# First attention: two key tiles weighed back to back in every second step

## What was changed

The weighing of a step of odd number moves from two steps behind its scores to one step behind, next to the weighing of the step before it. Even steps then have two weighings, odd ones none.

```diff
     for g, s in every:
         before, s2 = divmod(g * STEPS + s - BEHIND, STEPS)
-        sums = [("V", before, s2)] if before >= 0 else []
+        sums = [("V", before, s2), ("V", before, s2 + 1)] if before >= 0 and s2 % 2 == 0 else []
         units = [("S",) + u for u in runs[g, s]]
```

## The program it belongs to

```python
x = x + attn_a(layernorm(x))      # 32 heads of 8, 8 key/value heads, rope, causal
x = x + ffn(layernorm(x))         # silu(gate) * up, 256 -> 1024 -> 256
x = x + attn_b(layernorm(x))      # 16 heads of 16, biases, causal
x = x + ffn(layernorm(x))
# attn_a:
scores = einsum('bhqd,bhkd->bhqk', q, k) / sqrt(hd)
weight = softmax(where(causal, scores, -inf), axis=-1)
out = einsum('bhqk,bhkd->bhqd', weight, v).transpose(0, 2, 1, 3).reshape(B, N, D) @ wo
```

## The kernel as it stood

| | us |
|---|---|
| time, median of 3 runs | 505.5 (504.82 to 511.57) |
| the profiled execution's own time | 503.73 |
| its span on the slowest core | 501.7 |
| TensorE busy | 439.9 (88%) |
| VectorE busy | 347.1 (69%) |
| ScalarE busy | 265.5 (53%) |
| GpSimd busy | 83.8 (17%) |

### Its profile

The page is one execution under the profiler, slowest core; times in us unless marked ns, Lnnn a source line. Parts: engine busy times, 40 slices in busy tenths (PEclk is TensorE's granted clock), DMA queues, the critical chain, the costliest instruction groups (busy, mean ns, idle before and its releaser), DMA issues.

```text
span 501.7 us, 8705 instructions; the slowest of 8 cores (496.2 to 501.7 us)
## 1 busy us (share of the span) xinstructions
PE 439.9 (88%) x2976; PEld 241.1 (48%) x2976; DVE 347.1 (69%) x1129; ACT 265.5 (53%) x420; POOL 83.8 (17%) x113
## 2 busy tenths in 40 slices
PE   0785768899999999999999899989998996898687
PEld 0442222233333333333333246769876874555487
DVE  2676887999899999999898025463362569676433
ACT  2473414466676666767577775440555324356432
POOL 9500020032241504123230311200000000000000
PEclk9996587999999999999999999999999999799979
DMA  6324200102010020202000000000000000000000
GB/s 175 94 84 121 62 3 23 40 2 79 6 62 25 23 61 23 63 1 64 21 4 0 3 1 1 1 0 1 0 0 2 1 2 0 0 3 2 1 1 22
DMA packets 16603, 13.57 MB, mean 27 GB/s; under 512 B 3888, under 2 KB 15152, under 8 KB 16560
## 3 DMA queue, kind: packets, MB, share of 16 engines
q1 hardware_dynamic: 15248, 12.56, 8.8%
q10 hardware_dynamic: 1312, 0.46, 0.3%
HBM read 10.46 MB, written 2.36 MB: 26 GB/s over the span
## 4 chain that ended last, share of the span: by engine, by line
PE 62%; DVE 18%; issue 8%; ACT 6%; DMA 5%; SPq 1%; ACTq 0%; DVEq 0%
PE PS L1482 16%; PE PS L1389 12%; PE PS L1356 9%; PE PS L1373 9%; DVE mx L989 6%; DVE masked L983 3%; DMA w_qkv_a<-in_w_qkv_a 2%; PE PS L1397 2%; PE PS L1555 2%; PE PS L1645 1%; DVE neg_m L1008 1%; PE PS L1631 1%; PE PS L1585 1%; DVE mx_b L1159 1%; ACT work L721 1%
## 5 line engine op out<-in xcount | busy, mean ns | idle before, releaser
L721 ACT ACTIVATE work<-PS 128x1024 f32<-128x1024 f32 (+1 forms) x192 | 146.8, 811 | 84.4 <-PE PS L1373 83.2
L983 DVE CUSTOM_DVE_ANT_0 masked<-PS,mask_wide 128x128 bf16<-128x128 f32 (+3 forms) x256 | 112.8, 485 | 14.9 <-PE PS L1356 13.3
L1356 PE MATMUL PS<-KT,QT 96*128 96x512 bf16 (+3 forms) x384 | 110.8, 349 | 8.0 <-DVE mx L989 3.3
L1373 PE MATMUL PS<-QT,KT 128*128 128x512 bf16 (+3 forms) x384 | 93.6, 335 | 3.1 <-ACT work L721 1.8
L989 DVE TENSOR_REDUCE mx<-PS 128x1 f32<-128x512 f32 x128 | 83.1, 683 | 7.5 <-PE PS L1356 7.3
L1389 PE MATMUL PS<-work,V 128*32 128x512 f32 (+3 forms) x768 | 82.4, 502 | 0.6 <-POOL work L611 0.2
L611 POOL TENSOR_SCALAR_AFFINE_SELECT work<-work 128x512 f32<-128x512 f32 x64 | 40.7, 635 | 223.0 <-ACT work L721 223.0
L1356 PEld LDWEIGHTS PS<-KT,QT 96*128 96x128 bf16 x384 | 32.4, 100 | 89.1 <-DVE mx L983 39.1
L1373 PEld LDWEIGHTS PS<-QT,KT 128*128 128x128 bf16 x384 | 35.4, 100 | 31.1 <-ACT work L721 7.0
L1082 DVE TENSOR_TENSOR h_sb<-gate_sb,PS 128x512 f32<-128x512 f32 (+1 forms) x24 | 14.3, 597 | 34.8 <-ACT gate_sb L752 34.8
L752 ACT ACTIVATE gate_sb<-PS 128x512 f32<-128x512 f32 (+1 forms) x24 | 12.6, 527 | 46.9 <-PE PS L1482 46.8
(11 more groups left out here) (154 smaller groups left out, 614.7 us busy)
## 6 DMA issues: line engine op xcount, KB each, us to landing
scratch_a<-attn_mem SPq DMA_DIRECT2D x4, 512.0 KB, 3.7
w_piece<-in_w_gate_up SPq DMA_DIRECT2D x8, 256.0 KB, 2.6
QT<-scratch_a SPq DMA_DIRECT2D x16, 96.0 KB
x<-in_x SPq DMA_DIRECT2D x2, 512.0 KB, 9.4
QT<-scratch_a SPq DMA_DIRECT2D x16, 64.0 KB
w_piece<-in_w_down SPq DMA_DIRECT2D x4, 256.0 KB, 2.8
w_qkv_b<-in_w_qkv_b SPq DMA_DIRECT2D x1, 768.0 KB, 7.3
QT<-scratch_a SPq DMA_DIRECT2D x16, 32.0 KB
```

The source lines that it names most:

```text
L721: nc.scalar.activation(PT[:, step % 3, 2 * half:2 * half + 2, off:NT], PS[:, 2 * half:2 * half + 2, off:NT], ACT.Exp, scale=SCALE_A).then_ ...
L983: last = nc.vector.tensor_tensor_reduce(out=masked[:, (len(UNITS) * g + n) % 2, x0 * w:(x0 + 1) * w], in0=PS[:, bank, x0 * w:(x0 + 1) * w] ...
L1356: last = nc.tensor.matmul(dst, QT[0:MAX_ROW, g % 3, i // CHUNK, h, i % CHUNK * P:(i % CHUNK + 1) * P], KT[0:MAX_ROW, g, k0:k0 + w], start= ...
L1373: last = nc.tensor.matmul(PS[:, h, off:NT], KT[:, g, j * P:(j + 1) * P], QT[:, g % 3, c, h, off:NT], start=True, stop=True)
```

## A guess before measuring

TensorE (49.3 of 50 us busy) and VectorE (46.5) were taken as joint bounds, coupled by three PSUM banks. VectorE's stalls 14 us, less 7.4 for refilling and 1.3 in the last group, gave about +5: 510 us, range 500 to 518.

## Measured

Run time went up by 2.9%.

The changed kernel takes 521.42 us (median of 4 runs, 520.74 to 522.1) against 508.4 us (4 runs) before: a ratio of 1.029, 95% interval 1.024 to 1.035, slower. The forecast was 510 us, within 500 to 518 us.

A forecast was written before the change was run, and what follows sets the result against it.

The forecast's parts named there:

- The fixed part of a weighing, 0.21 us, may be hidden in a pair: First attention: the second of two back-to-back weighings may hide its fixed part, 48 pairs, 10 us if TensorE alone set the pace.
- VectorE runs dry for 0.6 or 0.4 us at a wide pair, 14 us in all: Seven groups with S units: two weighings outlast a full ring's 2.05 us at four of six pairs, 28 x 0.5 = 14 us.
- Odd steps without a weighing let TensorE refill the ring and save half of the old waits, 7.4 us: Odd steps of the first attention: TensorE refills the ring, which may save half of VectorE's 14.8 us of waits, 7.4 us.
- 6.6 us were forecast net: Seven groups with S units: 14 us of VectorE standing still, less 7.4 us saved by refilling the ring.
- The last group, without S units, gains 1.3 us: Last group of the first attention: with no S units to starve, hidden fixed parts save 6 x 0.21 = 1.3 us.
- Nothing changes behind the first attention: Part after the first attention: the forecast's sum has no term for it.

## Afterwards

### Why the prediction was wrong in its size

The direction and the place were right, slower by stalls around the double weighing, but 510 us with at most 518 was forecast and 521.4 us came. The main cause of the outcome is that steps with two weighings now alternate with steps without one. During the two weighings neither VectorE, which takes row maxima of score units (S), nor ScalarE, which takes exponentials of transposed scores (T), is fed for nearly 2 us; from there to the next pair TensorE runs into their short queues, three ring banks for S and two halves for T, and stands. In four groups of the first attention TensorE's idle time went from 2.15 to 7.26 us, and a group from 28.71 to 29.87 us.

That the alternation does it, and not that the two weighings follow each other or the early place of one of them, two runs show. With both weighings left in the even step but a T piece and an S unit put between them, a group took 31.09 us. With one weighing in every step, each one step behind its scores, it took 28.55 us, as before. A third run places the loss: with the double weighing in groups 1 to 5 alone, four of these groups took 119.48 us, as in the changed kernel (119.47), and the part ahead of them 53.6 us, as before (54.0).

Point by point:

- *The fixed part of a weighing, 0.21 us, may be hidden in a pair.* Right: the time that TensorE's weighings cover fell by 82.4 - 74.2 = 8.2 us, 0.17 us for each of 48 pairs. The Trainium skill's page "TensorEngine Tiling (Array Packing)", section "Key Properties", says that a change of tiling mode drains TensorE; the weighing uses four groups of 32 columns and its neighbours all 128, and the trace agrees in so far as 0.17 us a pair went when one such change each way was saved; no run separates the drain from the rest of the fixed part. It shortened nothing, since TensorE then waited longer.
- *VectorE runs dry for 0.6 or 0.4 us at a wide pair, 14 us in all.* The sum was right: VectorE's waits for S units grew by 29.7 - 14.8 = 14.9 us. Single gaps in four groups were up to 1.00 us; at the pair in the timeline the ring was not full, and VectorE had two units left, not three, when it began. But these gaps were taken for the cost, us for us, and for the whole of it. In four groups VectorE's waits grew from 6.7 to 14.3 us, by 1.9 a group, and a group by 1.16 only. That 14 us come near the 12.4 that the attention lost is in part luck, as 2.3 of these came at its end, almost all without S units. And with the maxima halved, so that VectorE is busy for 75 us of 111, the change still lengthens the first attention by 7.2 us, from 240.6 to 247.8.
- *Odd steps without a weighing let TensorE refill the ring and save half of the old waits, 7.4 us.* This is the step that failed. The ring has three banks and T two halves, so TensorE can't work far ahead between two pairs: from 60 to 300 us its matmuls waited 10.0 us for ring banks, before 4.9, and 5.9 us for exponentials, before 1.8. Nothing was given back: VectorE's waits grew by the whole 14.9 us, not by 14 - 7.4. In the seven groups with S units 6.6 us were forecast net, and about 10.1 came: 4.3 in the first part of the attention, which had been counted like any other group, and 5.8 in the five groups after it. In that first part VectorE is the fuller engine (on core 5 before, from 52.9 to 106.9 us, busy for 46.89 of 54.00 us, TensorE for 45.38), and its waits for S units grew there from 4.3 + 2.1 to 7.3 + 3.4 us (after, from 50.5 to 108.8 us), by as much as the part grew.
- *The last group, without S units, gains 1.3 us.* Wrong in sign: the end of the attention lost 2.3 us. There TensorE waited longer for ScalarE. Its matmuls' waits for exponentials in the last group, before (278 to 307 us) and after (289.5 to 320 us):

```profile
PE PS L1373 <- ACT work L721: 1.8, 6, 0.4
```

```profile
PE PS L1373 <- ACT work L721: 4.1, 9, 0.8
```

- *Nothing changes behind the first attention.* It took 198.2 us in place of 194.4, at a lower granted clock. The whole part behind the first attention, with the same 1228 matmuls each time, on core 0 before and on cores 6 and 5 after (the third number from the end is the granted clock):

```profile
301.20:496.20 195.00, 172.70 (x1228) 137.66 (x1228) 105.67 (x292) 83.20 (x152) 3.30 (x7) 0.96 0.01 2
```

```profile
320.00:514.80 194.80, 172.49 (x1228) 137.58 (x1228) 105.66 (x292) 83.07 (x152) 3.29 (x7) 0.96 0.01 2
```

```profile
316.40:517.20 200.80, 179.09 (x1228) 141.52 (x1228) 105.69 (x292) 83.10 (x152) 3.29 (x7) 0.92 0.01 2
```

  At an equal clock this part is as long in the changed kernel as before, so the 3.8 us are the clock's. A kernel with halved maxima and no double weighing had 195.1 to 201.0 us here, so the double weighing is not needed for it. Why the clock falls longer in one kernel than in another stays open.

How the loss in the groups divides between the ring and ScalarE is not settled. Of TensorE's 7.26 us of idle time in four groups the profile puts 3.6 down to ring banks and 2.4 to exponentials, the rest being shorter gaps; before, 1.9 of the 2.15 us were for ring banks. The halved maxima put some 5 of the 12.4 us on VectorE's side, and no run made ScalarE lighter.

### What to carry to other kernels

Where one engine feeds two others through queues that hold about 2 us of work, as here, work that feeds neither is better spread out than grouped: putting two weighings of about 1 us together saved 0.17 us of TensorE's time, and yet each group of six pairs took 1.16 us longer. A gap on the consumer's side was not repaid by the free time that followed it, as the queue was too short to work ahead in (no run tried a longer one); count both the gap and the stop before the full queue. And look for a second consumer: with the first one relieved by halved maxima, 7.2 of the 12.4 us of loss were still there.

### What the runs showed of the hardware

The granted clock behind the first attention was not the same from kernel to kernel, nor from core to core, with the same instructions there: 195.00 us at 0.96 in the kernel before, 200.80 at 0.92 on a core of the changed one, and 216.00 at 0.78 on a core of the kernel with both the change and halved maxima. In 10 us stretches of core 5 it fell to 0.78 (421 to 431 us) and 0.82 in the kernel before, and to 0.73 (431 to 441 us) and 0.54 in the changed one: in parts of them, almost all of the last, TensorE ran at the lower of its two levels, 1.2 instead of 2.4 GHz. Ahead of the first fall TensorE had been busy 8.8 of 10 us in both kernels, and in the stretch itself 6.4. The double weighing has no part in that stage, so a comparison of two kernels that differ by 2 or 3% wants the stages apart: here 12.4 us of the first attention and 3.8 us of clock behind it.
